# Products of zeros on TensorE in routings and ahead of two expert passes, and late statistics between Newton steps, in a mixture-of-experts and linear-attention block

**Trace summary.** One profiled execution on the slowest core, in us unless ns is written; L12 is line 12 of the kernel. 1 busy time (PEld: TensorE's weight loads), 2 busy tenths in 40 slices (PEclk: granted clock), 3 DMA queues, 4 the chain that ended last, 5 costly groups with the idle time before them and its releaser, 6 DMA issues.

```text
span 660.5 us, 11436 instructions
## 1 busy us (share of the span) xinstructions
PE 471.0 (71%) x2877; PEld 374.8 (57%) x2877; DVE 469.6 (71%) x1646; ACT 246.8 (37%) x713; POOL 460.9 (70%) x441
## 2 busy tenths in 40 slices
PE   3938705993899698897757889974599479988000
PEld 3636605993898355464634456563599479976000
DVE  6893934664588499999899999978667246723951
ACT  3404202763476533142423143341266446733000
POOL 3067777777777647686777668874677777777773
PEclk9985866998799698899659898975699879999555
DMA  6999215994798300000110000012299479831331
GB/s 185 305 308 290 69 48 161 271 262 132 213 274 235 94 8 23 20 27 22 48 49 20 20 25 25 29 45 79 84 266 264 149 196 270 249 108 52 111 98 50
DMA packets 125872, 85.62 MB, mean 130 GB/s; under 512 B 10270, under 2 KB 117186, under 8 KB 125826
## 3 DMA queue, kind: packets, MB, share of 16 engines
q1 hardware_dynamic: 71938, 39.45, 20.4%
q0 software_dynamic: 12288, 25.19, 13.4%
q10 hardware_dynamic: 41600, 20.45, 11.1%
HBM read 39.70 MB, written 45.35 MB: 129 GB/s over the span
## 4 chain that ended last, share of the span: by engine, by line
PE 29%; POOL 26%; DVE 23%; issue 13%; DVEq 4%; ACT 2%; DMA 2%; POOLq 0%; ACTq 0%; SPq 0%
POOL y_tok L475 14%; POOL xs_rows L462 9%; PE bank L911 6%; PE bank L889 6%; PE bank L876 5%; DVE x L1273 3%; POOL w_ring L488 3%; PE bank L869 3%; DVE hot_slots L1351 3%; DVEq L1223 2%; DVE num_den L1355 2%; PE bank L726 2%; DVE xsT L1239 1%; DVE top_id L1130 1%; DVE group_stats L1017 1%
## 5 line engine op out<-in xcount | busy, mean ns | idle before, releaser
L462 POOL DMA_INDIRECT xs_rows<-xn,slots x192 | 196.5, 1023 | 97.7 <-issue 55.2
L475 POOL DMA_INDIRECT y_tok<-ys_rows,slots x192 | 189.5, 987 | 56.5 <-issue 54.6
L628 ACT ACTIVATE hT<-bank,w_ring 128x128 f32<-128x128 f32 x312 | 91.8, 365 | 129.8 <-PE bank L889 125.1
L1233 DVE COPY w_ring<-experts 128x257 f32 x312 | 83.8, 310 | 35.8 <-issue 19.2
L889 PE MATMUL bank<-xsT,w_ring 128*128 128x128 f32 x624 | 94.3, 290 | 13.4 <-DVE xsT L1239 13.3
L1239 DVE COPY xsT<-bank 128x384 f32<-128x384 f32 x104 | 57.3, 551 | 61.1 <-PE bank L869 60.8
L488 POOL TENSOR_TENSOR w_ring<-qk,v_aug 128x1152 f32<-128x1152 f32 x32 | 69.5, 2172 | 36.1 <-DVE hot_slots L1351 27.5
L889 PEld LDWEIGHTS bank<-xsT,w_ring 128*128 128x128 f32 x624 | 83.1, 203 | 18.4 <-DVE xsT L1239 18.2
L876 PE MATMUL bank<-w_ring,hT 128*128 128x128 f32 x624 | 89.1, 280 | 1.2 <-ACT hT L628 1.2
L869 PE MATMUL bank<-ident,xs_in 128*128 128x128 f32 x312 | 54.7, 289 | 46.2 <-DMA xs_in<-xs_rows 33.9
L911 PE MATMUL bank<-w_ring,tri 128*128 128x360 f32 (+1 forms) x192 | 74.9, 530 | 10.9 <-POOL w_ring L488 10.6
(11 more groups left out here) (155 smaller groups left out, 687.7 us busy)
## 6 DMA issues: line engine op xcount, KB each, us to landing
xs_in<-xs_rows SPq DMA_DIRECT2D x104, 192.0 KB
ys_rows<-ys_out ACTq DMA_DIRECT2D x104, 192.0 KB
xs_rows<-ys_out SPq DMA_DIRECT2D x2, 4992.0 KB, 26.1
xs_rows<-xn,slots POOLq DMA_INDIRECT x192, 2.3
y_tok<-ys_rows,slots POOLq DMA_INDIRECT x192, 2.5
out_dram<-x SPq DMA_DIRECT2D x7, 256.0 KB, 2.4
x<-in_L_attn_x_dram SPq DMA_DIRECT2D x2, 512.0 KB, 4.6
out_dram<-x SPq DMA_DIRECT2D x4, 64.0 KB, 1.6
```

What stands on the lines that cost most here:

```text
L462: pool.indirect_dma_start(xs_rows[g], bass.IndirectOffsetOnAxis(slots[:, n, k:k + 1], 0), xn[:, n, :], None).then_inc(xs_scattered[g], 16)
L475: pool.indirect_dma_start(y_tok[:, g * GT + t, k, :], None, ys_rows[g], bass.IndirectOffsetOnAxis(slots[:, g * GT + t, k:k + 1], 0)).then_ ...
L628: ins = act.activation(hT[:, C % 2, u * P:(u + 1) * P], bank[2 + C % 2][:, u * P:(u + 1) * P], ACT.Gelu, bias=w_ring[:, C % RING, u, 2 * F ...
L1233: ins = dve.tensor_copy(w_ring[:, C % RING, u:u + 1, :], experts[:, bass.ds(e, 1), :])
```

**Old kernel.**

| what | value |
|---|---|
| median of three runs | 662.95 us (661.61 to 663.0) |
| the profiled execution's own time | 662.26 us |
| its span, first to last instruction | 660.5 us |
| mean granted TensorE clock | 0.84 of full speed |
| busy: TensorE, VectorE, GpSimd, ScalarE | 71%, 71%, 70%, 37% of the span |
| chain that ended last, by engine | TensorE 29%, GpSimd 26%, VectorE 23%, issue 13% |
| in that chain, GpSimd's gathers and scatters | 14% and 9% of the span |
| granted clock, 320 to 340 us and 440 to 460 us (routings 2 and 3) | 0.50 and 0.50 |
| granted clock, 160 to 180 us and 520 to 540 us (starts of expert passes 1 and 3) | 0.68 and 0.66 |
| granted clock, 480 to 520 us (expert pass 2) | 1.00 |

**Task.**

```python
def _layernorm(x, axis=-1, eps=1e-05):
    m = jnp.mean(x, axis=axis, keepdims=True)
    v = jnp.var(x, axis=axis, keepdims=True)
    return (x - m) / jnp.sqrt(v + eps)
...
    def _L0_attn_ref(x, qkv_w, qkv_b, out_w, out_b):
...
        q = jax.nn.relu(q) + FEATURE_EPS
        k = jax.nn.relu(k) + FEATURE_EPS
        kv = jnp.cumsum(jnp.einsum('bhld,bhle->bhlde', k, v), axis=2)
        k_cum = jnp.cumsum(k, axis=2)
        num = jnp.einsum('bhld,bhlde->bhle', q, kv)
        den = jnp.maximum(jnp.einsum('bhld,bhld->bhl', q, k_cum)[..., None], DEN_EPS)
        out = num / den
        out = jnp.transpose(out, (0, 2, 1, 3)).reshape(b, l, e)
        return out @ out_w.T + out_b

    def _L0_ffn_ref(x, ws1, bs1, ws2, bs2, We1, Be1, We2, Be2, Wr, br):
...
        E = 32 - 1
        K = 4 - 1
...
        shared = _gelu(x @ ws1 + bs1) @ ws2 + bs2
        aff = jax.nn.softmax(x @ Wr + br, axis=-1)
        vals, idx = jax.lax.top_k(aff, K)
        gates = jnp.sum(jax.nn.one_hot(idx, E, dtype=x.dtype) * vals[..., None], axis=-2)
...
            h = _gelu(x @ W1 + B1)
            return (acc + g[..., None] * (h @ W2 + B2), None)
...
        return shared + routed + x
    x = L0_attn_x
    x = x + 0.5 * _L0_ffn_ref(_layernorm(x, axis=-1), L0_ffn_ws1, L0_ffn_bs1, L0_ffn_ws2, L0_ffn_bs2, L0_ffn_We1, L0_ffn_Be1, L0_ffn_We2, L0_ffn_Be2, L0_ffn_Wr, L0_ffn_br)
    x = x + _L0_attn_ref(_layernorm(x, axis=-1), L0_attn_qkv_w, L0_attn_qkv_b, L0_attn_out_w, L0_attn_out_b)
    x = x + 0.5 * _L0_ffn_ref(_layernorm(x, axis=-1), L0_ffn_ws1, L0_ffn_bs1, L0_ffn_ws2, L0_ffn_bs2, L0_ffn_We1, L0_ffn_Be1, L0_ffn_We2, L0_ffn_Be2, L0_ffn_Wr, L0_ffn_br)
    return x
```

**Modification.** A buffer of zeros, 128 x 512 in bf16, is made by VectorE at the start. A helper issues products of it with itself into a PSUM bank that holds nothing needed then: 32 at the very start of TensorE's program; 16 or 36 after the logits of routings 2 and 3; 12 after the projection that lies in routing 2; 20 at the end of routings 2 and 3; and 8 ahead of expert passes 1 and 3, once the pass's rows have been scattered and the pass before has been read. On VectorE the statistics of the eight late tiles of the first group, which stood after the early rows, are issued one by one behind the Newton steps of the early tiles (stages 6 to 13), and the first of them waits for the late tiles' load.

```diff
--- before.py
+++ after.py
@@ -140,6 +140,7 @@
         run_end = sb("run_end", [P, E])
         run_base = sb("run_base", [P, E])
         zero_row = sb("zero_row", [P, E])
+        idle_rows = sb("idle_rows", [P, 4 * P], BF16)
         slot_of = sb("slot_of", [P, GT, E])
         slot_f = sb("slot_f", [P, GT, TOPK])
         slots = sb("slots", [P, TILES, TOPK], U32)
@@ -194,6 +195,7 @@
         zeros_made = sem("zeros_made")
         slots_zeroed = [sem(f"slots_zeroed{g}") for g in range(GROUPS)]
         consts_made = sem("consts_made")
+        idle_rows_made = sem("idle_rows_made")
         pool_step = sem("pool_step")
         dve_step = sem("dve_step")
         w_transposed = sem("w_transposed")
@@ -703,6 +705,13 @@
 
         @block.tensor
         def _(pe):
+            def keep_warm(n, b):
+
+                for _ in range(n):
+                    pe.matmul(bank[b][:], idle_rows[:, 0:P], idle_rows[:], start=True, stop=True)
+
+            pe.wait_ge(idle_rows_made, 1)
+            keep_warm(32, 5)
             pe.wait_ge(consts_made, 1)
 
             def quad(g, j):
@@ -780,9 +789,13 @@
                     ins.then_inc(w_transposed, 1)
                 if q < GROUPS:
                     shared_first(q)
+                if q >= GROUPS:
+                    pe.wait_ge(sums_read, CUTS * GT * (g + 1))
+                    keep_warm(16 if q == GROUPS else 36, 2)
                 if q == GROUPS:
                     quad(1, 0)
                     project(1, 0)
+                    keep_warm(12, 2)
 
                 pe.wait_ge(chosen_ready, q + 1)
                 for t in range(GT):
@@ -799,6 +812,8 @@
                 pe.wait_ge(tile_expert_ready, q + 1)
                 pe.matmul(bank[6][0:1, P:P + CHUNKS], tile_expert[:], pack[:], start=True, stop=True
                           ).then_inc(expert_row_done, 1)
+                if q >= GROUPS:
+                    keep_warm(20, 2)
 
             def shared_h(q, j):
                 n = shared_before(q) * QUADS + j
@@ -860,6 +875,10 @@
                 pe.wait_ge(shared_out_read, QUADS * GROUPS)
                 if q >= GROUPS:
                     pe.wait_ge(sums_read, CUTS * TILES)
+                if q % GROUPS:
+                    pe.wait_ge(ys_ready, CHUNKS * q)
+                    pe.wait_ge(xs_scattered[1], 16 * GT * TOPK * (q // GROUPS + 1))
+                    keep_warm(8, 5)
 
                 def transposes(C, i):
                     r = C % RING
@@ -988,6 +1007,7 @@
 
         @block.vector
         def _(dve):
+            dve.memset(idle_rows[:], 0.0).then_inc(idle_rows_made, 1)
             steps = [0]
 
             def mark(ins):
@@ -1042,11 +1062,19 @@
                                                    op0=ALU.mult, op1=ALU.mult)
                 return ins
 
+            late_stats = [0]
+
             def group_norms(q, lo, hi, last):
 
                 for k in range(1, NORM_STAGES):
                     ins = norm_stage(k, (q % GROUPS) * GT, lo, hi, group_norm)
-                    if k == NORM_STAGES - 1:
+                    if not last and 6 <= k < 6 + GT - EARLY:
+                        if k == 6:
+                            dve.wait_ge(x_loaded[0], 16)
+                        landed = mark(ins)
+                        late_stats[0] = mark(norm_stage(0, 0, EARLY + k - 6, EARLY + k - 5, group_norm))
+                        dve.wait_ge(dve_step, landed)
+                    elif k == NORM_STAGES - 1:
                         ins.then_inc(group_norm_ready, 1)
                         dve.wait_ge(group_norm_ready, norm_count(q, early=not last))
                     else:
@@ -1070,8 +1098,7 @@
                     link(norm_stage(0, first, 0, EARLY, group_norm))
                     group_norms(q, 0, EARLY, False)
                     group_rows(q, 0, EARLY_QUADS)
-                    dve.wait_ge(x_loaded[0], 16)
-                    link(norm_stage(0, first, EARLY, GT, group_norm))
+                    dve.wait_ge(dve_step, late_stats[0])
                     group_norms(q, EARLY, GT, True)
                 elif q == 1:
                     dve.wait_ge(x_loaded[1], 16)
```

**Effect.** About level: a run takes 0.30% less time than it did.

The changed kernel took 661.34 us in the median of 13 runs (659.01 to 662.43), the kernel before 662.95 us in 13 runs beside it. The ratio is 0.9970 (95% interval 0.9957 to 0.9982): faster by 2.0 us (1.2 to 2.9) of the 662.95. The ratio is taken over all the runs and not from the two medians, which differ by 1.6 us. The profiled execution took 661.37 us, with a span of 659.6 us and a mean granted clock of 0.86.

What follows compares the result with a forecast made beforehand. GpSimd moves rows almost without a pause from the fourth routing's slot numbers on, so only bringing those forward counts. Terms -0.9, -1.0, +0.8 and -0.5 sum to -1.6 us, giving 661.4 us, range 658.6 to 664.4.

Steps and rivals of the forecast that it cites:

- First routing: First routing: eight late statistics, 1.64 us, leave VectorE's path, half returns as longer steps; opening products fit; -0.9 us.
- The condition that was named: Start of TensorE's program: the 32 opening products fit ahead of the first transposes only if the clock rises within about 5 us.
- Second expert pass: Start of the second expert pass: eight products at the slow clock cost about 0.8 us and return 1.8; -1.0 us.
- Third routing: Third routing and attention behind it: twenty products, 4.3 us, use up the slack, twelve ahead of the counts may be late; +0.8 us.
- Fourth routing: Fourth routing: faster clock returns at most VectorE's 1.67 us wait for ranks; 36 products do not quite fit ahead of counts; -0.5 us.

**Why the prediction was right on the time and wrong in its steps.**

The forecast was 661.4 us and a small gain; the kernel took 661.34 us, ratio 0.9970. The sum held by luck, because its errors cancelled. By the ratios of kernels with one part each, the first routing's two parts gave -1.8 us where -0.9 was forecast, the eight products ahead of two expert passes -0.2 for -1.0, the fourth routing's products -1.4 for -0.5, and the twenty products at the end of the third routing +1.9, where +0.8 stood for that whole routing. The main cause of the outcome: two gains, in the first and in the fourth routing, of which one block of the change gave back a large part. The 32 opening products and the late statistics together gave 0.9973 and, in that trace, an earlier first scatter (34.17 us instead of 35.30). The fourth routing's products alone gave 0.9979 (interval up to 1.0001), with the ranks at 1.75 us instead of 3.13. The twenty products at the end of the third routing cost 3.5 us where they stand, and the change without them took 658.82 us, ratio 0.9942.

- **First routing, -0.9, all of it from moving the late statistics, with opening products that only had to fit: the step failed.** It took VectorE's chain as the limit whatever TensorE does. VectorE's own lead came as forecast: with the statistics alone it had the late rows 0.95 us sooner. But in the kernel before TensorE's first logits were done only 0.15 us ahead of VectorE (16.18 and 16.33 us). With the statistics alone the time did not move (1.0001) and the first scatter came 0.28 us later: VectorE waited 1.56 us for logits that TensorE began later and made in 3.60 us, a slow-clock pace (3.62 us at a granted 0.50 in the fourth routing of the kernel before). Nor did the opening products alone move the first scatter (35.31 us against 35.30). With both, the same logits took 1.97 to 2.10 us and the scatter started at 34.17 and 34.26 us in two traces; in a third, where the clock came back later, it started at 35.77. So the opening products were not only something that has to fit. They took away the wait that the statistics uncover. The condition that was named, a clock that rises within about 5 us, held: the products took 0.43 us each up to about 4.24 us and 0.22 behind it, and the block ended at 9.84 us, ahead of the first transposes.
- **Second expert pass, -1.0 from eight products ahead of it, a cost of 0.8 against a return of 1.8: the step failed.** The cost was right: eight products took 3.57 us, and the first transposes came about 1 us late. The return was too high: the transposes themselves were still slow (1.49 us instead of 1.51, at a granted 0.50 from 166 to 168 us), and what the first chunks gained was gone in the whole change, and down to 0.4 us with the eights alone, at the end of the pass. With the eights alone the time was that of before (0.9997). What takes the rest of the lead in the pass was not tried.
- **Third routing, +0.8 for twelve products ahead of the counts and twenty at the end: right in direction, but the slack was misread.** The twelve, of which it was said that they may be late, made the counts about 1 us late. The twenty were priced at 4.3 us and set against the 5.05 us from the next attention's first transpose to VectorE's first sums. They took 5.86 us, since they began at a granted clock of 0.50 after TensorE had waited 2.43 us. Nor were the 5.05 us slack, since a transpose, a copy, a projection and the sums lie between the two marks. In the kernel before TensorE began the sums at 349.56 us and VectorE took them at 352.81; VectorE can take them 1.10 us after their begin (353.68 to 354.78 after the change), so the slack was 2.15 us. 5.86 less 2.15 is 3.7, and VectorE waited 3.55 us. Without the twenty the granted clock was 0.50 there, the sums took 4.21 us instead of 2.20, and VectorE still waited only 0.67 us. The fast clock was bought where almost nothing waited for it.
- **Fourth routing, -0.5 from 36 products that keep the clock up for the ranks: right, on the low side.** The limit, VectorE's wait of 1.67 us for the ranks, was the right one. The 36 products end 0.3 us after VectorE's choice in the whole change, and 0.8 to 0.9 us after it in the change without the twenty and in the kernel with the fourth routing's products alone. So 0.8 to 1.4 us was won in the traces.

The steps do not add up trace by trace. An execution differs from the next by more than these terms: the 13 runs of the changed kernel lie 3.4 us apart. In the ratios the account closes within the intervals: the first routing's pair, the fourth routing's products and the eights multiply to 0.9949, and the whole change without the twenty, which also holds the products inside the third routing, measured 0.9942. The twenty then cost 1.9 us (0.3 to 3.4) by the ratios against 3.5 us at their place in one trace. Where the difference goes is open. So is the worth of the 16 and 12 products in the third routing, which no run took away.

How the clock moved within the blocks of zeros can be read in the whole change. Within the twenty of the third routing it went from a granted 0.50 (346 to 348 us) over 0.74 to 1.00 (350 to 352 us); from 348 to 352 us it read 0.50 in the change without them, but 1.00 in the kernel before. Within the 36 it went from 0.50 (452 to 454 us) over 0.79 to 1.00 (456 to 458 us); in the kernel before it read 0.50 from 450 to 462 us. The 36 took 9.40 us, 0.26 each, where the eights of the second pass, slow to their end, took 0.45 each. Within the opening 32 the pace shows it, 0.43 us each and then 0.22. The clock did not come back at the same point in every execution: with one and the same first routing it was back at about 25 us in one execution and near 30 us in another, and the first scatter started at 34.26 and 35.77 us.

**What to carry to other kernels.**

Work that only keeps a clock up must end before the next real work is ready; here twenty products ahead of an attention cost 3.5 us at their place, while its first sums, at half the speed (4.21 us instead of 2.20), cost 0.7 us of waiting without them. Before a chain on one engine is shortened, read when the other engine's part arrives: a lead of 0.95 us on VectorE brought nothing forward until TensorE made its logits in 1.97 to 2.10 us instead of 3.60. When several small parts are changed at once, a right sum says little about the parts, and only runs with one part alone show which of them to keep.

**What the runs showed of the hardware that was not expected.**

At the start of the span the granted clock in these profiles did not follow TensorE's pace. In the kernel before it reads 1.00 from 10 to 15 us, but eight transposes there take 1.94 us; after the change eight transposes take 1.09 us at 11.36 us, where it reads 1.00, and 1.97 us at 15.42 us, where it reads 0.50. After the change it reads 1.00 from the start to 14 us, while the opening products take 0.43 us each up to about 4.24 us and 0.22 behind it. So up to that point the clock is judged here by the durations of known instructions, not by that reading.

A small VectorE operation took 2.72 us while GpSimd multiplied. In the third routing after the change (VectorE, GpSimd), and in the fourth, where GpSimd shows no work from 456.91 to 465.57 us:

```profile
342.51 2.72 DVE L1194 TENSOR_TENSOR_SCAN run_end<-run_tiles,zero_row 128x31 f32<-128x31 f32 x1
...
342.96 2.18 POOL L490 TENSOR_TENSOR w_ring<-qk,v_aug 128x1152 f32<-128x1152 f32 x1
...
462.37 0.22 DVE L1194 TENSOR_TENSOR_SCAN run_end<-run_tiles,zero_row 128x31 f32<-128x31 f32 x1
```

The scan of 31 columns takes 0.22 us in the one and 2.72 us in the other, and ends 0.1 us after GpSimd's product. In the kernel before it was the operation two steps earlier, 2.84 us instead of 0.18, over the same product, and with only the fourth routing's products one five steps behind the scan, 2.54 us instead of 0.17. Each ends within 0.1 us of that product's end, though by the records it starts 0.3 to 0.6 us ahead of it; no run took the product away, so it is not shown that the product makes them long.
